# Exact score maxima one batch ahead, from three stacked key buffers, with a reordered prologue

**Profiler page.** How to read it: one execution, slowest core, us unless ns; L and a number is a source line. 1 busy time by engine, 2 the same in 40 slices (tenths; PEclk the granted TensorE clock), 3 DMA queues, 4 the chain that set the end, 5 groups by cost and what they waited for, 6 DMA issues and landing times.

```text
span 534.2 us, 8924 instructions
## 1 busy us (share of the span) xinstructions
PE 408.6 (76%) x3658; PEld 245.1 (46%) x3658; DVE 318.5 (60%) x581; ACT 217.9 (41%) x302; POOL 46.9 (9%) x54
## 2 busy tenths in 40 slices
PE   2595899998989999999895755368992678886470
PEld 1252655656555656565553333245651136664140
DVE  4757856776758595958639664624444236554427
ACT  1310225555554646465562323266640234432220
POOL 4040020202020202020001100100000000000000
PEclk9965558999999999999799667688997579998766
DMA  8900220505041323230000000000000000000000
GB/s 222 244 24 1 66 78 2 143 1 134 12 97 50 81 64 75 69 81 10 2 1 0 1 0 1 0 1 1 2 0 0 1 0 1 1 2 2 0 0 20
DMA packets 7098, 19.91 MB, mean 37 GB/s; under 512 B 2065, under 2 KB 2065, under 8 KB 7057
## 3 DMA queue, kind: packets, MB, share of 16 engines
q1 hardware_dynamic: 7058, 19.34, 14.2%
HBM read 9.83 MB, written 0.26 MB: 19 GB/s over the span
## 4 chain that ended last, share of the span: by engine, by line
PE 61%; DVE 15%; ACT 8%; DMA 7%; issue 5%; SPq 4%; POOL 1%; ACTq 0%; POOLq 0%; DVEq 0%
PE PS L589 57%; DVE mxp L1079 4%; DMA ctxf<-in_ctx 4%; ACT ctxf L469 3%; DMA arena<-k 2%; PE PS L922 2%; DVE sm L1046 2%; SPq L276 1%; SPq L264 1%; DVE o L1261 1%; SPq L254 1%; DMA qd<-mhl 1%; PE PS L817 1%; DVE sm L1292 1%; ACT yq L543 1%
## 5 line engine op out<-in xcount | busy, mean ns | idle before, releaser
L1079 DVE TENSOR_REDUCE mxp<-PS 112x1 f32<-112x500 f32 x192 | 122.1, 675 | 45.5 <-PE PS L589 45.4
L451 ACT ACTIVATE arena<-PS 125x896 f32<-125x896 f32 x96 | 86.7, 913 | 23.0 <-PE PS L589 22.5
L589 PE MATMUL PS<-arena,qd 96*112 96x500 f16 x192 | 79.9, 435 | 7.8 <-DVE mxp L1079 4.3
L589 PE MATMUL PS<-arena 125*32 125x112 f32 x1536 | 60.6, 278 | 1.9 <-ACT arena L451 1.3
L589 PE MATMUL PS<-qd,arena 98*125 98x224 f16 x384 | 57.5, 279 | 2.6 <-DMA qd<-mhl 2.6
L589 PEld LDWEIGHTS PS<-arena 125*32 125x32 f32 x1536 | 36.0, 114 | 35.0 <-issue 24.7
L589 PEld LDWEIGHTS PS<-qd,arena 98*125 98x125 f16 x384 | 45.0, 146 | 13.7 <-issue 5.9
L589 PEld LDWEIGHTS PS<-arena,qd 96*112 96x112 f16 x192 | 26.9, 141 | 39.0 <-DVE mxp L1079 22.2
L469 ACT ACTIVATE ctxf<-PS,wa,sm 128x1500 f32<-128x1500 f32 x16 | 25.6, 1599 | 38.7 <-PE PS L589 38.7
L589 PE MATMUL PS<-ctxf,wa 97*128 97x500 f32 x48 | 31.0, 743 | 13.1 <-DMA ctxf<-in_ctx 10.0
L589 PE MATMUL PS<-turned,wb 128*128 128x512 f32 (+1 forms) x80 | 33.0, 537 | 9.0 <-ACT tmp L567 3.3
(11 more groups left out here) (209 smaller groups left out, 520.0 us busy)
## 6 DMA issues: line engine op xcount, KB each, us to landing
arena<-k SPq DMA_DIRECT2D x96, 93.8 KB, 2.2
ctxf<-in_ctx SPq DMA_DIRECT2D x8, 562.5 KB, 14.3
wb<-in_b SPq DMA_DIRECT2D x6, 722.0 KB, 4.3
wa<-in_a SPq DMA_DIRECT2D x1, 463.5 KB, 3.6
x<-in_x SPq DMA_DIRECT2D x1, 256.0 KB, 2.7
qd<-mhl SPq DMA_DIRECT2D x16, 1.8 KB
out_x<-nat SPq DMA_DIRECT2D x1, 256.0 KB, 2.1
ctxf<-in_ctx SPq DMA_DIRECT2D x1, 46.9 KB
```

Source lines behind the costliest of these rows:

```text
L451: act.activation(pt[t % 3][0:KT, :].rearrange("r (k n) -> r k n", k=2), PS[0:KT, STB + 2 * (t % 2):STB + 2 * (t % 2) + 2, 0:448], ACT.Exp) ...
L589: return pe.matmul(out, lhsT, rhs, start=start, stop=stop, **kw)
L1079: dve.tensor_reduce(mxp[:, j:j + 1], PS[0:PAIR, piece_bank(j, attend), 0:CW], AX.X, ALU.max)\
```

**Starting point.**

- median of three runs: 534.67 us (532.07 to 537.55)
- the profiled execution's own time: 535.99 us
- its span: 534.2 us
- mean granted TensorE clock: 0.853
- TensorE busy: 408.6 us (76%)
- VectorE busy: 318.5 us (60%)
- ScalarE busy: 217.9 us (41%)
- GpSimd busy: 46.9 us (9%)

**Task.**

```python
def _L0_xattn_ref(x, y, Wq, bq, Wk, bk, Wv, bv, Wo, bo):   # 16 heads of 8
    q = _split_heads(x @ Wq + bq)
    k = _split_heads(y @ Wk + bk)
    v = _split_heads(y @ Wv + bv)
    scores = jnp.einsum('bhqd,bhkd->bhqk', q, k) * scale
    weights = jax.nn.softmax(scores, axis=-1)
    out = jnp.einsum('bhqk,bhkd->bhqd', weights, v)
    ...
def bitnet_linear(x, W, b):
    w_scale = jnp.maximum(jnp.mean(jnp.abs(W)), 1e-05)
    qW = jnp.sign(W) * (jnp.abs(W) > 0.5 * w_scale).astype(W.dtype)
    i_scale = jnp.maximum(jnp.max(jnp.abs(x)), 1e-08) / 127.0
    qx = jnp.clip(jnp.round(x / i_scale), -128.0, 127.0)
    return jnp.einsum('...i,oi->...o', qx, qW) * (w_scale * i_scale) + b
...
vis = bitnet_linear(dinov2_features, W_d2v, b_d2v)          # dinov2_features is the context
image_embeds = bitnet_linear(vis, W_img, b_img)
...
x = x + jnp.tanh(g_xattn[0]) * _L0_xattn_ref(_layernorm(x), ctx_768, ...)
x = x + jnp.tanh(g_ffn[0]) * _L0_ffn_ref(_layernorm(x), ...)
x = x + jnp.tanh(g_xattn[1]) * _L1_xattn_ref(_layernorm(x), ctx_768, ...)
x = x + jnp.tanh(g_ffn[1]) * _L1_ffn_ref(_layernorm(x), ...)
```

**Patch.** Three stacked key buffers and three query buffers replace two; the keys are made three batches ahead of the attended one, the pieces one to two batches ahead, two in each step, through PSUM banks 0 and 1. Values, keys, turned maxima and features share bank 2. The first inputs are loaded in parts. The prologue makes the pieces of batch 0 and six of batch 1, the keys of batches 0 to 3 and the values of batches 0 and 1. The magnitudes of the context are taken in 24 parts within batches 0 to 3, and the features are made in batches 4 to 7. The factor of the scores moves from the queries into the exponential. The offset of the integers in the features is now a 97th row of the product, and in the keys of the second attention it is part of the bias, instead of a product with a constant each. The ternary forms of six weights are made within batch 7.

```diff
-            for n in range(B):
-                sp.dma_start(ctxf[0:DC, n, :], d_ctx[0:DC, n, :]).then_inc(S(f"ctx{n}_loaded"), 16)
+            context(0, 1)
+            sp.dma_start(wa[:, half:], d_a[:, half:]).then_inc(S("wa_loaded"), 16)
+            context(1, 2)
+            stack(0)
+            context(2, 3)
+            stack(1)
+            context(3, 4)
+            shift(0)
+            stack(2)
+            context(4, 6)
+            context(6, 8)
+            for b in range(B - 1):
...
+                shift(b + 1)
+                if b + 3 < B:
+                    stack(b + 3)
...
-        VALUES, KEYS, FEATURES, TURN = (0, 0, 1, 2), (5, 6, 7), (8, 9, 11), 10
-        PIECES = range(1, 9)
+        VALUES, KEYS, TURN = (0, 2, 4, 6), (5, 7, 9), 8
+        QBANK = (6, 7, R2, R1)
+        KBANK = ((3, 4, 5), (3, 4, 5), (R2, 3, 4), (6, 7, R2))
+        VBANK = ((6, 7, R2, 3), (4, 5, 6, 7))
+        M0BANK = 5
+        FEATURES = {4: (1, 3, 11), 5: (1, 3, 5, 7, 9, 11), 6: (1, 3, 5, 7, 9, 11), 7: (1, 2, 3, 4, 5, 6, 7, 8, 9)}
+        STEP0 = ((6, 7, 8), (9, 10, 11), (12, 13), (14, 15), (16, 17), (18, 19), (20, 21), (22, 23))
+        def pieces_at(b, t):
+            if t < TURN:
+                if b + 1 >= B:
+                    return []
+                return [(1, i) for i in STEP0[t]] if b == 0 else [(b + 1, 8 + 2 * t + i) for i in range(2)]
+            return [(b + 2, 2 * (t - TURN) + i) for i in range(2)] if b + 2 < B else []
...
+            def piece(n, i):
+                block, c = i // NC, i % NC
+                if n == 0 and i % (2 * NC) == 0:
+                    pe.wait_ge(S("qd_ready"), block // 2 + 1)
+                    pe.wait_ge(S(f"first{block // 2}"), 48)
+                if n and i == 0:
+                    pe.wait_ge(S("qd_ready"), G + n)
+                    pe.wait_ge(*stacked(n))
+                if n * NS + i >= 2:
+                    pe.wait_ge(S("s_maxed"), n * NS + i - 1)
+                mm(PS[0:BR, R0 + i % 2, 0:CW], qd[n % 3][0:96, BR * block:BR * block + BR],
+                   ks[n % 3][0:96, block // 2, CW * c:CW * c + CW]).then_inc(S("s_made"), 1)
...
-            pe.wait_ge(S("qf_ready"), G)
-            pe.wait_ge(S("ones"), 1)
-            for n in range(1, B):
-                pe.wait_ge(S(f"ctx{n}_loaded"), 16)
...
+            piece(0, 2)
+            piece(0, 3)
+            values(0, 1, VBANK[0][1])
+            piece(0, 4)
+            piece(0, 5)
+            values(0, 2, VBANK[0][2])
...
+            for b in range(B):
+                n, m = b + 1, b + 3
+                for t in range(NT):
+                    k = b * NT + t
+                    if k + 1 < B * NT:
+                        scores(k + 1)
+                    for of, i in pieces_at(b, t):
+                        piece(of, i)
...
+                        keys(m, c, R2)
+                    weighted(k)
...
+                        values(n, j, R2)
...
+                        turn_max(n, R2)
...
+                        features(f)
...
-                        mm(PS[:, PB, 0:CW], T("d2v", 128)[0:DC], f16view(yq[p], CW * c, CW, DC), stop=False)
-                        mm(PS[:, PB, 0:CW], T("d2v", 128)[0:DC], negoff[0:DC, 0:CW], start=False)\
-                            .then_inc(S("vis_made"), 1)
+                mm(PS[:, R2, 0:CW], T("d2v", 128)[0:97], f16view(yq[n % 2], CW * (f % NC), CW, 97))\
+                    .then_inc(S("vis_made"), 1)
...
-                mm(PS[:, 5 + c, 0:CW], w, f16view(yq[n % 2], CW * c, CW), stop=False)
-                last = mm(PS[:, 5 + c, 0:CW], w, negoff[:, 0:CW], start=False)
+                last = mm(PS[:, 5 + c, 0:CW], w, f16view(yq[n % 2], CW * c, CW), stop=name == "kv")
+                if name == "img":
+                    last = mm(PS[:, 5 + c, 0:CW], w, negoff[:, 0:CW], start=False)
```

More of the change, by code:

```diff
@@ L42 @@
 PAIR = 2 * SQ
-NS = (H // 2) * NC
+BR = PAIR
+NB = QC // BR
+NS = NB * NC
 VG = 8
@@ L278, in _, with shift @@
-            pipeline(sp, step)
+                        sp.dma_start(ks[n % 3][32 * slot:32 * slot + 32, g, :], k12[n % 2][32 * g:32 * g + 32, part, :])\
+                            .then_inc(stacked(n)[0] if n else S(f"first{g}"), 16)
+            def shift(n):
+                sp.wait_ge(S("mhl_ready"), n + 1)
+                if n >= 3:
+                    sp.wait_ge(S("st_made"), (n - 2) * NT)
+                for r in range(2):
+                    sp.dma_start(qd[n % 3][96 + r:97 + r, :].rearrange("o (a n) -> o a n", a=NB),
+                                 mhl[:, r, :]).then_inc(S("m_sent"), 16)
@@ L351, in integers @@
[L351 to L380, removed]
+            queries(1)
@@ new lines, in _ @@
+            link(pool.memset(arena[96:98, 3000:6000], ONES))
+            link(pool.memset(spare[96:98, :], ONES))
+            pool.sem_inc(S("stack_ones"), 1)
+            pool.wait_ge(S("qd_ready"), G + 1)
+            queries(2)
+            pool.wait_ge(S("qd_ready"), G + 2)
+            for p in range(2):
+                link(pool.memset(yq[p][DC:DC + 1, :], MAGIC16))
+            pool.sem_inc(S("y_ones"), 1)
+            for b in range(B):
+                if b == 3:
+                    allmax("ctx")
+                    integers(0)
+                if b == 4:
+                    integers(1)
+                if b == 5:
+                    integers(2)
+                    integers(3)
+                if b == 6:
+                    integers(4)
+                    integers(5)
+                    allsum("sabs_rest", slice(1, 7))
+                if b == 7:
+                    integers(6)
+                    integers(7)
+                if b + 3 < B:
+                    queries(b + 3)
+                if b == 0:
+                    allsum("sabs_d2v", slice(0, 1))
@@ L410, in _ @@
         def _(act):
-            act.wait_ge(S("wa_loaded"), 16)
+            act.wait_ge(S("wa_first"), 16)
             act.activation(tg, wA("gates"), ACT.Tanh).then_inc(S("gates_ready"), 1)
[L413 to L419, removed]
@@ L421, in _, with keys_high @@
-            act.wait_ge(S("bqs_ready"), 1)
+            act.wait_ge(S("turn"), 1)
+            act.activation(turned[:, :], PS[:, PVB, :], ACT.Copy).then_inc(S("turned"), 1)
+            def keys_high(n, c, bank):
+                act.wait_ge(S("k_made"), n * NC + c + 1)
+                if n == 2 and c == 0:
+                    for g in range(G):
+                        act.wait_ge(S(f"first{g}"), 48)
+                elif n > 2:
+                    act.wait_ge(*stacked(n - 2))
+                act.activation(k12[n % 2][:, 0, CW * c:CW * c + CW], PS[:, bank, 0:CW], ACT.Copy)\
+                    .then_inc(S("k1_ready"), 1)
@@ L465, in _ @@
-            pipeline(act, step)
+            for n in range(2):
+                for j in range(4):
+                    values_out(n, j, VBANK[n][j])
+            for n in (2, 3):
+                for c in range(NC):
+                    keys_high(n, c, KBANK[n][c])
+            weights(0)
+            for b in range(B):
+                for t in range(NT):
+                    if b * NT + t + 1 < B * NT:
+                        weights(b * NT + t + 1)
+                    if t in KEYS and 1 <= b < B - 3:
+                        keys_high(b + 3, KEYS.index(t), R2)
+                    if t in VALUES and 1 <= b < B - 1:
+                        values_out(b + 1, VALUES.index(t), R2)
+                    if b == 3 and t == 10:
+                        act.wait_ge(S("colsum_made"), 1)
+                        act.activation(T("d2v", 128)[DC:DC + 1, :], PS[DC:DC + 1, R2, 0:128], ACT.Copy, scale=1.0 / OFF)\
+                            .then_inc(S("colsum_ready"), 1)
+                    if feature_at(b, t) is not None:
+                        features_out(feature_at(b, t))
@@ new lines, in values, with features @@
+            def values(n, j, bank):
+                for k in range(3):
+                    lo = KT * (3 * j + k)
+                    last = mm(PS[0:KT, bank, 128 * k:128 * k + 128], ctxf[0:97, n, lo:lo + KT], wA("wv", 97))
+                last.then_inc(S("v_made"), 1)
+            def features(f):
+                n = f // NC
+                pe.wait_ge(S("y_ready"), n + 1)
+                mm(PS[:, R2, 0:CW], T("d2v", 128)[0:97], f16view(yq[n % 2], CW * (f % NC), CW, 97))\
+                    .then_inc(S("vis_made"), 1)
@@ new lines, in turn_max, with query_group, scores @@
+            def turn_max(n, bank):
+                pe.wait_ge(S("mneg_ready"), n + 1)
+                pe.transpose(PS[0:NB, bank, 0:BR], mneg[:, :], ident[0:BR, 0:BR]).then_inc(S("m_turned"), 1)
+            def query_group(g):
+                mm(PS[0:96, QBANK[g], :], wA("wq")[:, 96 * g:96 * g + 96], turned[:, :]).then_inc(S("q_made"), 1)
+            def scores(k):
+                n, t = k // NT, k % NT
+                if t == 0:
+                    if n == 0:
+                        pe.wait_ge(S("stack_ones"), 1)
```

(187 more changed lines are left out.)

500 lines of the change are left out of this document (199 added, 301 removed).

**Predicted.** It took a serial prologue to bound the kernel before the attention loop and TensorE within it. Savings of 15 + 27 + 5 = 47 us gave 487.5 us; it predicted 487 us, 8 times in 10 between 473 and 503 us.

**Effect.** Change in run time: -9.8%.

The changed kernel takes 481.41 us (median of four runs, 478.15 to 484.76) beside 533.37 us for the kernel before: a ratio of 0.902, with a 95% interval of 0.893 to 0.911. Run again later beside the experiments it took 478.71 us (0.901, 0.894 to 0.909). The profiled execution has a span of 480.4 us, 53.8 us less than the 534.2 us of before, and a mean granted TensorE clock of 0.890 (before 0.853). The traced execution of the kernel before is one of its slower ones (535.99 us at a lower clock than most), so about 2 us of the 53.8 are not the change (the medians are 52.0 us apart); the medians here take in all executions, the ratios leave the slow ones of both kernels out.

A forecast was written before the change was run, and what follows sets the result against it.

The forecast's parts named there:

- 15 us for the prologue: Ahead of the attention loop: attention would start near 49 us instead of 63.90 us, saving 15 us.
- 27 us for the loop: Attention loop: less TensorE work and fewer waits, less 4 us given back by VectorE, would save 26 to 28 us.
- 5 us behind it: Behind the loop: 24 fewer products for the keys and six ternary weights taken earlier would save 5 us.
- The 9 us that the forecast added for a low clock: Prologue: TensorE at a low clock for part of it was put at 9 us, giving an attention start near 49 us.
- the wait for contexts and the magnitudes: Old prologue: 19.28 us waiting for contexts and 8.12 us of magnitudes; only one context needed now, magnitudes moved into the loop.
- The waits at the boundary between batches and for maxima: Loop: stacks, shift and maxima a batch ahead would remove these waits, about 2 us a batch, 16 us.
- VectorE was said to need 24 us: Batches 1 to 3: maxima, keys and magnitudes take 24 us, about as much as TensorE needs; 4 us given back.
- Work taken off TensorE: Loop: moved keys, values and maxima take off some 9 us, the second product of the features 5 us.
- The ternary weights: Behind the loop: six taken earlier, counted with the 24 fewer products of the keys in a 5 us saving.
- The way to a slower kernel: Shared bank and in-order VectorE queue serialise TensorE, low clock lasts into loop, 29 us a batch: 540 us; slower by over 1%: 0.02.

**Why the prediction was right, and which of its terms were not.**

The forecast was 487 us (473 to 503), as a sum of 15 us for the prologue, 27 us for the loop and 5 us behind it. The medians fell from 533.4 to 481.4 us. In the traces 8.2 us were gained up to the first scores of batch 0, 15.1 us from there to the copy of its output, 24.5 us in batches 1 to 7 and 6.0 us behind the last copy, 53.8 us in all. The total was right; that the terms come so near to it is in part luck, as a stretch that was left out and a wait that was priced far too high cancel.

**The main cause** is that TensorE, which sets the time up to the last output, is kept supplied from 10 us on, works at the full clock sooner and has less to do. Before, it waited for contexts until 26 us and was then busy for 21.6 of the 29.6 us to the first scores, behind the splitting of the queries and maxima; now it is busy for 34.0 of the 36.7 us from 10.6 us to the first scores. Before, its clock was 0.64 from the first scores to the first output, which took 38.5 us; now the first scores come 8.2 us sooner, and from there to the first output it takes 23.5 us at a clock of 1.00, with 278 matmuls in place of 295. Batches 1 to 7 take 158.4 us in place of 182.9, in which TensorE is busy 16.2 us less and idle 8.3 us less. The last 6 us are 24 products with a constant that the second attention no longer makes. Of these only the last part was shown by an experiment alone; the division of the others is read from the traces.

**The prologue: 15 us said, and the size is right by luck.** The forecast let attention start at 63.90 us before and at 49 us after. In the traces those are points at which the chain of latest work comes back to TensorE (63.90 and 49.81 us, 14.1 us apart), and they are not the same work. The first scores of batch 0 start at 55.56 us before, beside the magnitudes, and at 47.34 us after: 8.2 us. The 9 us that the forecast added for a low clock are too many: in the trace of the changed kernel with the products of a constant put back, whose prologue is the same and whose clock was 1.00 all through it, the first scores came at 43.7 us, 3.6 us sooner. The forecast also took the wait for contexts and the magnitudes as costs that could be struck out. In the kernel before, with the wait alone taken out, the time was the same (531.57 us, ratio 0.994 to 1.002): the first maximum came only 4.1 us sooner, as VectorE was busy with magnitudes and query splits until 26.2 us. With the last five magnitudes moved into batch 0 as well, the first scores came another 0.5 us sooner (49.9 us), and the kernel was no faster (543.12 us, ratio 1.003 to 1.022). From there to the first output it took 45.5 us, with TensorE idle for 6.2 us, because features and a part of the next stack needed the scale of all contexts, and at a clock of 0.59. The changed kernel spreads the magnitudes over batches 0 to 3 and makes the features in batches 4 to 7, so nothing in batch 0 hangs on the scale. When 11 of its magnitudes went back ahead of the loop it took 492.59 us, 11.2 us more.

**The loop: 27 us said; between first and last output alone the trace gave 24.5 us, and its terms were mis-sized both ways.**
- Batch 0 had no term for its clock. From its first scores to its output it gave 15.1 us: the clock was 0.64 before and 1.00 after, and the 30 matmuls for keys, values and features that stood in it before are elsewhere now. The two were not separated.
- The waits at the boundary between batches and for maxima were put at 2 us a batch, 16 us. TensorE was idle for only 13.5 us in batches 1 to 7 before, and 8.3 us of that went: 5.1 us ahead of the pieces, the products whose maxima are taken (waits for stacked keys and for maxima), 2.6 us ahead of the values (ScalarE's copies of the features) and 1.8 us ahead of the turned maxima, with 1.2 us of new waits against them. The wait of the scores for the sent maxima stayed (1.8 us before, 2.2 us after). With the maxima sent late again and the first scores of a batch after the last step, the changed kernel took 483.23 us, 1.8 us more by the medians and 2.2 us by the trace; the stacks of keys were still sent ahead in it.
- VectorE was said to need 24 us in batches 1 to 3 and to give 4 us back. It was busy 21.5 to 22.5 us there and gave nothing back that shows: batch 1 takes 23.7 us with 7 magnitudes and 23.8 us without, and batch 4, with VectorE busy 18.94 us, takes the same 24.0 us as batch 2 with 22.54 us.
- Work taken off TensorE was put at 9 us for moved keys, values and maxima and 5 us for the products of the constant in the features, 14 us. TensorE's busy time fell by 16.2 us in batches 1 to 7 alone. The products of the constant were recorded there as 21 matmuls, busy 7.8 us; with 24 of them put back in the changed kernel, batches 4 to 7 took only 1.0 to 1.6 us more, but there part of them falls into idle time.

What each of moved keys, moved features, pieces in pairs and the third stack is worth was not isolated: the third buffer can't be taken out without also taking out the pieces made two batches ahead. That division of the 24.5 us is read from counts and waits, not shown.

**Behind the loop: right (5 us said, 6.0 us measured), for half of its reason.** With the 24 products of the second attention put back the part behind the last copy took 257.8 us, as before the change (257.2); without them it took 251.2 and 248.9 us in two traces of the changed kernel. The ternary weights, which the forecast also counted, gave nothing that shows.

**The way to a slower kernel** did not come: the one shared bank did not serialise TensorE, which is busy 23.9 of 24.0 us in batches 2 to 4. Its condition, a low clock that lasts into the loop, held in the kernel before (0.50 from 64 to 80 us), and longer when its context wait was taken out and its last magnitudes were moved into batch 0 (0.50 for over 30 us from the first scores on). In the changed kernel the clock was 1.00 from the first scores to the first output.

The two levels of TensorE's clock are seen here, 0.50 (1.2 GHz) and 1.00 (2.4 GHz). In the kernel before, the profile has TensorE busy for all of the 16 us from 64 to 80 us, and the clock stayed at 0.50. The Trainium skill says in "TensorE: Matmul & The Clock Gate", section "What's actually happening", that throttled is the default state and activity releases it. That a busy engine is enough to release it is not what this trace shows.

**What to carry to other kernels.**

Before a wait at the head of the chain is priced, look for what stands right behind it on the other engines: in the kernel before a wait of 19 us was worth nothing when it was taken out alone, as VectorE was busy until the same moment. When work is moved out of a prologue, move its first use too: the old kernel, whose features in batch 0 needed the scale of all contexts, got no faster when its magnitudes were taken later, while the changed one makes the features in batches 4 to 7. Before a stage is said to start where the critical chain returns to an engine, look up its first instruction: here attention had started 8.3 us earlier, beside the work that seemed to hold it up. And look at an engine's clock in the first stage behind a prologue with gaps: here that stage, at a clock of 0.64 before and 1.00 after, gave 15.1 us with its moved work, over half of what the other seven batches gave together.

**What the hardware showed that was not expected.**

TensorE can be busy without a gap in the profile, which models the ends of matmuls, and stay at half its clock. Windows of the kernel before: 44 to 64 us, then 64 to 80 us, within batch 0.

```profile
44.00:64.00 20.00, 14.54 (x60) 9.20 (x58) 16.69 (x29) 5.18 (x8) 0.38 (x1) 0.50 0.19 45
64.00:80.00 16.00, 16.00 (x109) 9.59 (x113) 8.52 (x14) 3.68 (x6) 3.01 (x2) 0.50 0.23 65
80.00:84.00 4.00, 4.00 (x25) 2.25 (x17) 2.49 (x4) 0.88 (x3) 0.00 (x0) 0.55 0.01 2
```

The clock was 0.50 all through 16.00 busy us of 16, and rose only behind 80 us. In the old kernel without its context wait the same work rose from 0.57 in 60 to 64 us to 1.00 in the next 4 us. What decides this was not found; the same kernel also differs between executions (the changed one had 0.86 and 0.92 behind 26 us of its prologue, and with only the products of the constant put back it had 1.00).

The profile has GpSimd idle for some 7 us between its reduction over partitions and the next ordinary instruction. Two rows of the kernel before (start us, us, engine, line, idle before):

```profile
61.51 0.38 POOL L316 PARTITION_ALL_REDUCE sm<-sm  x1 [29.25 <-DVE sm L1049]
69.07 3.01 POOL L354 TENSOR_SCALAR yq<-ctxf,sm 96x1500 f32<-96x1500 f32 x2 [7.18 <-issue]
```

With the context wait taken out and the late magnitudes moved, the same idle time is 6.89 us, and it is 6.88 us in the changed kernel. Part of it is the wait for the scales from VectorE: in the first of these two they were ready at 69.57 us and GpSimd's next instruction starts at 75.21 us, so some 5.6 us remain, for which the trace shows no wait. About as much (5.57 us) stands in the changed kernel between an ordinary instruction and the next reduction of this kind. Spans on GpSimd are rough in these profiles, so the reduction itself may have run for longer than its recorded 0.38 us.
